# The end of the output stage in another order, and the first chunk of the quantised stage in four slices

## The chip, the cores and the metric

One core of a Trainium2 chip runs the whole program. The metric is device time in microseconds of one execution. Each engine (TensorE or PE, VectorE or DVE, ScalarE or ACT, GpSimd or POOL, SyncE or SP) works through its own list of instructions in order; between engines there are only semaphores, written by hand.

## The reference

Two blocks of a gated transformer run over 1792 rows (8 batches of 224) of width 512. The last two steps of the second block are the ones that matter here:

```python
# end of the second block's attention: project, normalise, add with a gate
out = einsum('bnf,fd->bnd', out, Wout)
out = (out - mu) * rsqrt(var + 1e-6) * ln_scale + ln_bias
x = x + tanh(g_xattn[1]) * out
# quantised feed-forward on layernorm(x)
scale = max(max(abs(y)) / 32767, 1e-12)      # one scale for the whole tensor
y = clip(round(y / scale), -32768, 32767) * scale
up, gate = act_qdq(y @ w_up.T), act_qdq(y @ w_gate.T)   # then sigmoid, products, w_down
```

The scale of `y` is a maximum over all of `y`, so no product of the feed-forward can begin before the last row of `y` is there.

## The kernel before

`phase_attention_out` is the output stage. It goes over 14 row tiles of 128 rows (`NE`, numbered 0 to 13 here). For each tile TensorE multiplies by `Wout` in three passes per product (`three`: the operands are split in a high and a low part). VectorE takes mean and variance from PSUM (L1621, L1625), GpSimd turns them into a factor and an offset (`moments`, L1533 to L1537), ScalarE normalises into `z` (L1581), GpSimd multiplies `z` by the gated layer-norm scale (L1556), VectorE adds `z` to `x` (L1638) and takes the moments of the new `x` (L1640, L1642), GpSimd runs `moments` again, ScalarE writes the normalised `y` (L1595), VectorE takes its largest magnitude (L1631), TensorE transposes `y` (L1663), and ScalarE copies the transpose to `y_all` (L1586). SP stores the new `x` (L1518). The loop is skewed: in turn `e` of 17 an engine works on tile `e` for the first steps, on `e - 1` for the addition, `e - 2` for `y`, and `e - 3` for the transpose and the maximum. Turns 14 to 16 only drain the pipeline. Within a turn the order is written out by hand: ScalarE copies the transpose of tile `e - 3` ahead of writing `y` of tile `e - 2`, and VectorE takes the maximum of tile `e - 3` ahead of the addition of tile `e - 1`. The buffers of `z`, `y` and the small statistics are rings of two.

A barrier of all engines ends the stage. Then `phase_quantised_ffn` begins. SP at once loads the first two weight tiles (`p_land`, L1835). VectorE reduces the maxima to one number, with a TensorE transpose between, and has the inverse scale `iy` with the reciprocal on L1702 (the semaphore `y_steps` then stands at 4). ScalarE first splits off the high part of weight tile 0 (`hi(0, 0, 0)`, L1891, which waits for the load), and then goes over the 4 chunks of 448 columns of `y_all` (each 4 slices `kt` of 448, so 1792 elements per partition): scale and round (L1928), and take the high part `yh` (L1930). VectorE makes the low weight part (`lo(0, 0)`, L2000) and, for each chunk, the low part `yl` (L2072). TensorE's `project` of weight tile 0 waits for `yl` of a chunk, and then runs 12 matmuls of 448 columns for it (4 slices times three passes); ScalarE reads the result from PSUM (L1898). There are 24 weight tiles in all, 4 chunks each.

Of the kernel before, what the change touches and what calls it, by code (L numbers as in the profile page):

```python
# [1460 lines left out]
def phase_attention_out(nc, psum, ident, tg, ymax, y_all, d):  # L1461
# [3 lines left out]
    with Mem(nc, "p5") as m:  # L1465
# [18 lines left out]
        x_new, mv2_ready, rs2_ready, y_ready, max_done = (  # L1484
            s("x_new"), s("mv2_ready"), s("rs2_ready"), s("y_ready"), s("max_done"))
        tr_ready, tr_read = s("tr_ready"), s("tr_read")

        def rows(name, e):
            return d[name][P * e:P * (e + 1), :]

        with nc.Block() as block:
# [32 lines left out]
            @block.gpsimd  # L1524
            def _(pool):
                own = Chain(pool, pool_own)
                nc.gpsimd.memset(nhalf[:, :], -0.5).then_inc(nhalf_ready, 1)
                pool.wait_ge(nhalf_ready, 1)

                def moments(mv, rs, e, eps, done):  # L1530

                    i = e % 2
                    own.step(nc.gpsimd.tensor_scalar(rs[:, i, 0:1], mv[:, i, 1:2], eps, 1.0, ALU.add, ALU.mult))  # L1533
                    own.wait()
                    own.step(nc.gpsimd.tensor_tensor(rs[:, i, 0:1], rs[:, i, 0:1], nhalf[:, :], ALU.pow))
                    own.wait()
                    nc.gpsimd.tensor_scalar(rs[:, i, 1:2], mv[:, i, 0:1], rs[:, i, 0:1], -1.0, ALU.mult, ALU.mult  # L1537
                                            ).then_inc(done, 1)

                def bias(e):  # L1540

                    pool.wait_ge(x_in[e % RX], 16 * (e // RX + 1))
                    nc.gpsimd.tensor_tensor(xt[:, e % RX, :], xt[:, e % RX, :], bias_b[:, :], ALU.add).then_inc(x_biased, 1)

                pool.wait_ge(ln_ready, 2)
                bias(0)
                for e in range(NE + 2):
                    if e < NE:
                        pool.wait_ge(mv1_ready, e + 1)
                        moments(mv1, rs1, e, 1e-6, rs1_ready)  # L1550
                    if e >= 2:
                        pool.wait_ge(mv2_ready, e - 1)
                        moments(mv2, rs2, e - 2, 1e-5, rs2_ready)
                    if e < NE:
                        pool.wait_ge(z_ready, e + 1)
                        nc.gpsimd.tensor_tensor(z[:, e % 2, :], z[:, e % 2, :], scale_b[:, :], ALU.mult).then_inc(z_scaled, 1)  # L1556
                    if e + 1 < NE:
                        bias(e + 1)

            @block.scalar  # L1560
            def _(act):
                def split(e):
                    act.wait_ge(a_in[e % RA], 16 * (e // RA + 1))
                    if e >= RA:
                        act.wait_ge(out_ready, e - RA + 1)
                    nc.scalar.activation(ah[:, e % RA], aland[:, e % RA], ACT.Copy).then_inc(a_hi, 1)

                for kt in range(KI):
                    act.wait_ge(w_in[2 * kt // KI], 16)
                    nc.scalar.activation(wh[:, kt, :], wland[:, kt, :], ACT.Copy).then_inc(w_hi, 1)  # L1570
                    if kt == KI // 2 - 1:
                        split(0)
                split(1)
                for e in range(NE + 3):
# [8 lines left out]
                    if e >= 3:  # L1583
                        k = e - 3
                        act.wait_ge(tr_ready, k + 1)
                        nc.scalar.activation(y_all[:, :, P * k:P * (k + 1)],  # L1586
                                             psum[:, 4 + k % 2, 0:KD * P].rearrange("p (k t) -> p k t", k=KD),
                                             ACT.Copy).then_inc(tr_read, 1)
                    if 2 <= e <= NE + 1:
                        k = e - 2  # L1590
                        act.wait_ge(rs2_ready, k + 1)
                        if k >= 2:
                            act.wait_ge(max_done, k - 1)
                            act.wait_ge(tr_ready, k - 1)
                        nc.scalar.activation(y[:, k % 2, :], xt[:, k % RX, :], ACT.Identity,  # L1595
                                             bias=rs2[:, k % 2, 1:2], scale=rs2[:, k % 2, 0:1]).then_inc(y_ready, 1)

            @block.vector
            def _(dve):
# [15 lines left out]
                dve.wait_ge(const_in, 32)  # L1615
                for tile in (scale_b, bias_b):
                    v.tensor_scalar(tile[:, :], tile[:, :], tg[0:P, 1:2], None, ALU.mult).then_inc(ln_ready, 1)
                for e in range(NE + 3):
                    if e < NE:
                        dve.wait_ge(out_ready, e + 1)  # L1620
# [7 lines left out]
                    if e >= 3:  # L1628
                        k = e - 3
                        dve.wait_ge(y_ready, k + 1)  # L1630
                        v.tensor_reduce(ymax[0:P, k:k + 1], y[:, k % 2, :], AX.X, ALU.max, apply_absolute_value=True  # L1631
                                        ).then_inc(max_done, 1)
                    if 1 <= e <= NE:
                        k = e - 1
                        x = xt[:, k % RX, :]
                        dve.wait_ge(z_scaled, k + 1)
                        dve.wait_ge(x_biased, k + 1)
                        v.tensor_tensor(x, x, z[:, k % 2, :], ALU.add).then_inc(x_new, 1)  # L1638
                        dve.wait_ge(x_new, k + 1)
                        own.step(v.bn_stats(st2[:, k % 2, :], x))  # L1640
                        own.wait()
                        v.bn_aggr(mv2[:, k % 2, :], st2[:, k % 2, :]).then_inc(mv2_ready, 1)  # L1642

            @block.tensor
            def _(pe):
# [65 lines left out]
def phase_quantised_ffn(nc, psum, ident, tg, ymax, y_all, ohi, olo, d):  # L1711
# [12 lines left out]
    with Mem(nc, "p6") as m:  # L1724
# [21 lines left out]
        s = m.sem  # L1746
        w_in, w_hi, w_lo = [s("w_in0"), s("w_in1")], s("w_hi"), s("w_lo")
        y_scaled, y_hi, y_lo = s("y_scaled"), s("y_hi"), s("y_lo")
        o_ready, o_read, g_max, u_max = s("o_ready"), s("o_read"), s("g_max"), s("u_max")
        act_held, dve_held = s("act_held"), s("dve_held")  # L1750
        q_ready, sig_ready, sig_up, sig_rounded, silu_done, g2_max = (
# [60 lines left out]
        def halves(e):  # L1812

            return ((0, KH), (KH, NI1)) if e == 0 else ((0, NI1),)

        def pieces(e):

# [2 lines left out]
        with nc.Block() as block:  # L1820
# [64 lines left out]
            def _(act):  # L1885
# [34 lines left out]

                act.sem_inc(o_read, RB)
                act.sem_inc(o_ready, RB)
                hi(0, 0, 0)
                act.wait_ge(y_steps, 4)
                for c in range(NC):

                    chunk = slice(CH * c, CH * (c + 1))
                    a(y_all[:, :, chunk], y_all[:, :, chunk], ACT.Copy, bias=MAGIC, scale=iy[:, :]).then_inc(y_scaled, 1)  # L1928
                    act.wait_ge(y_scaled, c + 1)
                    a(yh[:, :, chunk], y_all[:, :, chunk], ACT.Copy, bias=-MAGIC).then_inc(y_hi, 1)  # L1930
                with act.Fori(0, NI1 // 2) as i:
# [5 lines left out]
                act.wait_ge(y_lo, NC)  # L1937
                for n in range(NI1):
                    e = NI1 + n
                    if n + 1 < NI1:  # L1940
# [54 lines left out]
            def _(dve):  # L1995
# [69 lines left out]

                dve.sem_inc(w_lo, 2)
                y_vector(dve)
                lo(0, 0)
                for c in range(NC):
                    chunk = slice(CH * c, CH * (c + 1))  # L2070
                    dve.wait_ge(y_hi, c + 1)
                    v.scalar_tensor_tensor(out=yl[:, :, chunk], in0=y_all[:, :, chunk], scalar=-MAGIC,  # L2072
                                           in1=f(yh[:, :, chunk]), op0=ALU.add, op1=ALU.subtract).then_inc(y_lo, 1)
# [59 lines left out]
            def _(pe):  # L2133
                y_tensor(pe)

                def project(e, par, c):
                    pe.wait_ge(y_lo, c + 1)
                    pe.wait_ge(o_read, e * NC + c + 1)
                    for kt in range(KD):
                        chunk = slice(CH * c, CH * (c + 1))  # L2140
                        ins = three(nc, psum[:, NC * par + c, 0:CH], wh[:, par, kt, :], wl[:, par, kt, :],
                                    yh[:, kt, chunk], yl[:, kt, chunk], kt == 0, kt == KD - 1)
# [2 lines left out]
                with pe.Fori(0, NI1 // 2) as i:  # L2145
                    for par in (0, 1):
                        e = i * 2 + par
                        pe.wait_ge(w_lo, e + 1 + 2)
                        for c in range(NC):
                            project(e, par, c)  # L2150
                for n in range(NI1):
                    e = NI1 + n
                    pe.wait_ge(w_lo, e + 1 + 2)
# [97 lines left out]
```

## Time and profile before

| | us |
|---|---|
| time, median of 3 runs | 2704.45 (2703.76 to 2705.07) |
| time of the profiled execution | 2708.21 |
| its span | 2706.4 |
| PE busy | 2545.0 (94%) |
| DVE busy | 1796.2 (66%) |
| ACT busy | 1355.0 (50%) |
| POOL busy | 460.2 (17%) |

The span is counted from the first instruction to the last. A time such as 2282.74 is a place in this span. A busy share is an average over stages that have different limits: TensorE is busy for 94% of the span, but it stands nearly still between about 2270 and 2292.6 us, where the output stage drains and the quantised stage starts. That stretch is what the change touches.

### The profile page before, as it was taken

Reading aid. Unit: us, or ns where it says so; the run is one execution under the profiler, and the core shown is the slowest. Engines: PE = TensorE matmul, PEld = TensorE weight load, DVE = VectorE, ACT = ScalarE, POOL = GpSimd, SP = SyncE. Lnnn points to the kernel's source line nnn. Section 1 sums busy time; section 2 is a strip of 40 time slices with the busy share of each in tenths; the row PEclk is TensorE's granted clock in tenths of the full one; section 3 lists DMA queues with packets and bytes.
Section 4 is the critical chain, followed back from the end, with each engine's and each line's share of the span. In section 5 each row is a group of like instructions: output and inputs, shape, how many; then the busy total and the mean of one; then the engine's idle time right before and its main releaser. Section 6 shows DMA issues by size and latency. Waiting matters only on the chain. (4 is left out here: it accounts for less than half of the span.)

```text
span 2706.4 us, 46044 instructions
## 1 busy us (share of the span) xinstructions
PE 2545.0 (94%) x16219; PEld 2374.3 (88%) x16219; DVE 1796.2 (66%) x2963; ACT 1355.0 (50%) x2358; POOL 460.2 (17%) x741
## 2 busy tenths in 40 slices
PE   5899999989999999999999999999999777998589
PEld 4688889989999999999999999999999765997567
DVE  9777775347666777677766666776766555339864
ACT  5421112345555555555655555655555435347764
POOL 3110100001111111111111111111111156016000
PEclk8899999999999999999999999999999888999889
DMA  6522232452222232222232222222222062012553
GB/s 197 183 70 87 81 102 101 140 165 74 80 72 78 83 111 68 83 73 75 76 106 81 72 78 81 80 74 78 73 80 64 6 184 86 27 38 91 227 151 112
DMA packets 199926, 256.51 MB, mean 95 GB/s; under 512 B 12139, under 2 KB 165739, under 8 KB 199780
## 3 DMA queue, kind: packets, MB, share of 16 engines
q1 hardware_dynamic: 191588, 247.25, 30.3%
q10 hardware_dynamic: 8192, 7.35, 0.8%
q8 instruction: 86, 1.41, 0.2%
q14 instruction: 60, 0.49, 0.1%
HBM read 204.74 MB, written 49.81 MB: 94 GB/s over the span
## 5 line engine op out<-in xcount | busy, mean ns | idle before, releaser
L1255 ACT ACTIVATE p_p<-psum,p_negm 112x751 f32<-112x751 f32 x256 | 225.0, 884 | 313.3 <-DVE p_negm L1324 313.3
L1305 DVE TENSOR_TENSOR p_kt<-psum,p_kt 64x376 fp32r<-64x376 f32 (+1 forms) x256 | 140.1, 547 | 209.5 <-ACT p_kt L1238 207.7
L1199 POOL TENSOR_TENSOR p_hold<-p_rinv 112x1 f32<-112x1 f32 x256 | 49.9, 195 | 1330.6 <-DVE p_rinv L1331 1330.5
L1336 DVE TENSOR_TENSOR p_pt<-psum,p_pt 125x448 fp32r<-125x448 f32 (+1 forms) x384 | 226.9, 618 | 12.9 <-ACT p_pt L1263 9.3
L1200 POOL TENSOR_SCALAR p_p<-p_p,p_rinv 112x751 f32<-112x751 f32 x256 | 234.1, 914 | 0.0
L1324 DVE TENSOR_REDUCE p_negm<-psum 112x1 f32<-112x751 f32 x256 | 227.5, 928 | 9.3 <-issue 4.6
L133 PE MATMUL psum<-kv_wh,p_ch 128*125 128x256 f32 x768 | 223.9, 291 | 0.9 <-DVE p_kt L1305 0.9
L133 PE MATMUL psum<-kv_wh,kv_ch 128*125 128x256 f32 x768 | 218.3, 284 | 1.2 <-DVE p_kt L1305 1.2
L135 PE MATMUL psum<-kv_wh,p_cl 128*125 128x256 f32 x768 | 216.1, 281 | 0.0
L134 PE MATMUL psum<-kv_wl,p_ch 128*125 128x256 f32 x768 | 216.0, 281 | 0.0
L135 PE MATMUL psum<-kv_wh,kv_cl 128*125 128x256 f32 x768 | 215.1, 280 | 0.0
L134 PE MATMUL psum<-kv_wl,kv_ch 128*125 128x256 f32 x768 | 215.1, 280 | 0.0
L1238 ACT ACTIVATE p_kt<-psum 64x376 fp32r<-64x376 f32 (+1 forms) x256 | 122.5, 479 | 178.9 <-PE psum L135 177.2
L1433 PE MATMUL psum<-all_ident,p_p 112*125 112x112 f32 (+1 forms) x1536 | 202.6, 268 | 5.6 <-POOL p_p L1200 4.7
L1263 ACT ACTIVATE p_pt<-psum 125x448 fp32r<-125x448 f32 (+1 forms) x384 | 196.0, 547 | 9.9 <-PE psum L1433 4.8
L1433 PEld LDWEIGHTS psum<-all_ident,p_p 112*125 112x125 f32 (+1 forms) x1536 | 191.6, 175 | 9.7 <-POOL p_p L1200 4.9
L1444 PE MATMUL psum<-p_pt,p_v 125*128 125x448 f32 (+1 forms) x768 | 185.4, 378 | 9.7 <-DVE p_pt L1336 9.7
L782 ACT ACTIVATE p_hf<-psum,p_b 128x256 f32<-128x256 f32 x112 | 53.4, 477 | 260.8 <-PE psum L135 260.0
L133 PE MATMUL psum<-kv_ch,kv_wh 128*128 128x376 f32 x512 | 172.2, 336 | 5.3 <-DVEq L1351 5.3
L1418 PE MATMUL psum<-p_kt,p_qh 128*112 128x512 f32 (+1 forms) x512 | 173.8, 353 | 3.3 <-issue 3.3
L133 PE MATMUL psum<-p_ch,kv_wh 128*128 128x374 f32 x512 | 173.0, 338 | 0.0
L135 PE MATMUL psum<-kv_ch,kv_wl 128*128 128x376 f32 x512 | 172.6, 337 | 0.0
(294 smaller groups left out, 7497.1 us busy)
## 6 DMA issues: line engine op xcount, KB each, us to landing
kv_land<-in_ctx_t SPq DMA_DIRECT2D x256, 376.0 KB, 3.3
p_q<-scratch_qT SPq DMA_DIRECT2D x64, 224.0 KB
p_sq<-in_w_q SPq DMA_DIRECT2D x24, 384.0 KB, 3.6
scratch_wdq<-p_st SPq DMA_DIRECT2D x24, 384.0 KB, 2.6
scratch_upT<-all_y_all SPq DMA_DIRECT2D x10, 896.0 KB, 4.8
kv_wland<-in_wkv SPq DMA_DIRECT2D x8, 1024.0 KB, 8.7
p_ctxn<-in_ctx SPq DMA_DIRECT2D x8, 896.0 KB, 8.3
kv_x<-scratch_x SPq DMA_DIRECT2D x14, 512.0 KB, 3.8
```

The costliest lines, as they stand in the source:

```text
L133: nc.tensor.matmul(out, a_hi, b_hi, start=first, stop=False)
L134: nc.tensor.matmul(out, a_hi, b_lo, start=False, stop=False)
L135: return nc.tensor.matmul(out, a_lo, b_hi, start=False, stop=last)
L1200: nc.gpsimd.tensor_scalar(p[:, n % 4, 0:MK], p[:, n % 4, 0:MK], rinv[:, n % 4:n % 4 + 1], 1.0, ALU.mult, ALU.mult).then_inc(norm_done, 1)
L1255: nc.scalar.activation(p[:, n % 4, 0:MK], psum[0:TT, 2 * i:2 * i + 2, :].rearrange("p a n -> p (a n)")[:, 0:MK], ACT.Exp, bias=negm[:, n % ...
L1263: nc.scalar.activation(half_of_p(rows, h, c, 0), turned(rows, c), ACT.Copy).then_inc(at_hi, 1)
L1305: ins = v.tensor_tensor(kt_[DH:P, 1 - par, 2 * j + e, t0:t1], bank[DH * e:DH * (e + 1), 0:t1 - t0], f(kt_[0:DH, 1 - par, 2 * j + e, t0:t1] ...
L1324: v.tensor_reduce(negm[:, n % 4:n % 4 + 1], psum[0:TT, 2 * i:2 * i + 2, :].rearrange("p a n -> p (a n)")[:, 0:MK], AX.X, ALU.max, negate=T ...
L1336: v.tensor_tensor(half_of_p(rows, h, c, 1), turned(rows, c), f(half_of_p(rows, h, c, 0)), ALU.subtract).then_inc(at_done, 1)
L1418: nc.tensor.matmul(out, qh[:, par, h, cols], kt_[:, par, h, BK * b:c1], start=True, stop=False)
L1433: ins = nc.tensor.transpose(psum[0:rows, 4 + c % 2, at:at + TT], p[:, (2 * h + i) % 4, r0:r0 + rows], ident[0:TT, 0:TT])
L1444: ins = nc.tensor.matmul(psum[:, 5, 0:2 * S], v_[0:rows, par, t, h, :], pt[0:rows, slot, t % 2].rearrange("p a t -> p (a t)"), start=t == ...
```

## The change

Output stage:

- Of the last tile, `z` is multiplied by the scale on VectorE, right ahead of its addition, and no longer on GpSimd.
- In VectorE's turns 13 to 16 the maximum of `y` comes behind the addition and the moments of `x`.
- In ScalarE's turns 14 to 16 `y` is written ahead of the copy of the transpose.
- GpSimd waits in turns 14 and 15 for `y` of an earlier tile before it overwrites the small ring that this `y` reads.

Quantised stage:

- ScalarE begins with slices 0 and 1 of chunk 0, each scaled and split by itself, then splits weight tile 0, then takes slices 2 and 3. After that it does chunk 2 whole, and of chunk 3 the scaling.
- VectorE scales and splits chunk 1 by itself, and takes the high part of chunk 3. All low parts stay with it; those of chunk 0 come in four slices, with the low weight part behind the second.
- TensorE waits slice by slice in chunk 0 of weight tile 0, with waits that stand in the loop over pairs of weight tiles and so run at each even gate tile.

```diff
 # GpSimd, output stage
                     if e >= 2:
                         pool.wait_ge(mv2_ready, e - 1)
+                        if e >= NE:
+                            pool.wait_ge(y_ready, e - 3)
                         moments(mv2, rs2, e - 2, 1e-5, rs2_ready)
-                    if e < NE:
+                    if e < NE - 1:
                         pool.wait_ge(z_ready, e + 1)
 # VectorE, output stage
+                    if 3 <= e < NE - 1:
+                        top(e - 3)
                     if 1 <= e <= NE:
                         k = e - 1
                         x = xt[:, k % RX, :]
-                        dve.wait_ge(z_scaled, k + 1)
+                        if k < NE - 1:
+                            dve.wait_ge(z_scaled, k + 1)
+                        else:
+                            dve.wait_ge(z_ready, NE)
+                            v.tensor_tensor(z[:, k % 2, :], z[:, k % 2, :], scale_b[:, :], ALU.mult).then_inc(z_last, 1)
+                            dve.wait_ge(z_last, 1)
...
+                        if k == NE - 1:
+                            dve.wait_ge(rs2_ready, k - 1)
                         v.bn_aggr(mv2[:, k % 2, :], st2[:, k % 2, :]).then_inc(mv2_ready, 1)
+                    if e >= NE - 1:
+                        top(e - 3)
 # ScalarE, quantised stage
-                hi(0, 0, 0)
                 act.wait_ge(y_steps, 4)
-                for c in range(NC):
-                    chunk = slice(CH * c, CH * (c + 1))
-                    a(y_all[:, :, chunk], y_all[:, :, chunk], ACT.Copy, bias=MAGIC, scale=iy[:, :]).then_inc(y_scaled, 1)
-                    act.wait_ge(y_scaled, c + 1)
-                    a(yh[:, :, chunk], y_all[:, :, chunk], ACT.Copy, bias=-MAGIC).then_inc(y_hi, 1)
+                for kt in range(KD):
+                    if kt == 2:
+                        hi(0, 0, 0)
+                    y_scale(y_part(0, kt))
+                    y_high(y_part(0, kt), kt + 1)
+                y_scale(y_part(2))
+                y_high(y_part(2), KD + 1)
+                y_scale(y_part(3))
 # VectorE, quantised stage
+                dve.wait_ge(y_steps, 4)
+                v.tensor_scalar(y_all[y_part(1)], y_all[y_part(1)], iy[:, :], MAGIC, ALU.mult, ALU.add).then_inc(y_scaled_v, 1)
+                for kt in range(KD):
+                    if kt == 2:
+                        lo(0, 0)
+                        dve.wait_ge(y_scaled_v, 1)
+                        y_high(y_part(1), 1)
+                    dve.wait_ge(y_hi, kt + 1)
+                    y_low(y_part(0, kt))
+                y_low(y_part(1))
+                dve.wait_ge(y_hi, KD + 1)
+                y_low(y_part(2))
+                dve.wait_ge(y_scaled, KD + 2)
+                y_high(y_part(3), 2)
+                y_low(y_part(3))
 # TensorE, quantised stage
-                def project(e, par, c):
-                    pe.wait_ge(y_lo, c + 1)
+                def project(e, par, c, first=False):
+                    pe.wait_ge(y_lo, 1 if first else KD + c)
                     pe.wait_ge(o_read, e * NC + c + 1)
                     for kt in range(KD):
+                        if first and kt:
+                            pe.wait_ge(y_lo, kt + 1)
```

Here `y_part(c, kt)` is slice `kt` of chunk `c` (the whole chunk without `kt`); `y_scale` and `y_high` of ScalarE are the two activations of before on such a part; VectorE's `y_high` is a `tensor_scalar` that adds `-MAGIC`, and its `y_low` the `scalar_tensor_tensor` of L2072.

## Rows read from the trace of the kernel before

**Rows 1.** Chain that ended last, 2282 to 2306: start, length, what.

```profile
2282.74 3.51 DMA p_land<-scratch_wdq
...
2286.27 0.63 ACT p_wh L1891
...
2292.61 0.73 PE psum L133
...
2305.43 0.20 PE psum L133
```

**Rows 2.** Stretches: length, busy (count) PE, PEld, DVE, ACT, POOL, granted clock, DMA.

```profile
2296.00:2298.00 2.00, 2.00 (x7) 1.74 (x6) 0.84 (x1) 2.00 (x2) 0.00 (x0) 0.50 0.00 0
2298.00:2300.00 2.00, 2.00 (x11) 1.83 (x10) 1.18 (x1) 1.97 (x2) 0.00 (x0) 0.98 0.00 0
```

**Rows 3.** Timeline, ScalarE: start, length, instruction, [idle before, releaser].

```profile
2272.51 0.78 ACT L1581 ACTIVATE p_z<-psum,p_rs 128x512 f32<-128x512 f32 x1 [3.15 <-POOL p_rs L1537]
...
2279.22 0.80 ACT L1595 ACTIVATE p_y<-p_xt,p_rs 128x512 f32<-128x512 f32 x1
2281.23 0.60 ACT L1586 ACTIVATE all_y_all<-psum 128x512 f32<-128x512 f32 x1 [1.20 <-PE psum L1663]
```

**Rows 4.** Timeline, TensorE, the last transposes of the output stage.

```profile
2280.08 1.11 PE L1663 MATMUL psum<-all_ident,p_y 128*128 128x128 f32 x4 [1.39 <-ACT p_y L1595]
```

**Rows 5.** Timeline, VectorE, tiles 7 to 13 of the output stage.

```profile
2265.45 0.74 DVE L1638 TENSOR_TENSOR p_xt<-p_xt,p_z 128x512 f32<-128x512 f32 x1
...
2271.09 0.65 DVE L1631 TENSOR_REDUCE all_ymax<-p_y 128x1 f32<-128x512 f32 x1
2271.66 0.68 DVE L1638 TENSOR_TENSOR p_xt<-p_xt,p_z 128x512 f32<-128x512 f32 x1
...
2275.23 0.68 DVE L1638 TENSOR_TENSOR p_xt<-p_xt,p_z 128x512 f32<-128x512 f32 x1
...
2276.67 0.18 DVE L1642 BATCH_NORM_AGGREGATE p_mv<-p_st 128x2 f32<-128x6 f32 x1
```

**Rows 6.** Timeline, GpSimd, the same stretch.

```profile
2265.72 0.51 POOL L1533 TENSOR_SCALAR p_rs<-p_mv 128x1 f32<-128x1 f32 x1
...
2271.27 0.19 POOL L1533 TENSOR_SCALAR p_rs<-p_mv 128x1 f32<-128x1 f32 x1 [0.29 <-DVE p_mv L1625]
...
2273.70 1.27 POOL L1556 TENSOR_TENSOR p_z<-p_z,p_scale_b 128x512 f32<-128x512 f32 x1
...
2275.33 0.98 POOL L1535 TENSOR_TENSOR p_rs<-p_rs,p_nhalf 128x1 f32<-128x1 f32 x1
```

**Rows 7.** Timeline, VectorE, the inverse scale of y.

```profile
2284.13 0.16 DVE L1702 RECIPROCAL p_iy<-p_sy 128x1 f32<-128x1 f32 x1
```

**Rows 8.** Groups by line and shape, ScalarE: busy, mean ns, idle before.

```profile
L1928 ACT ACTIVATE all_y_all<-all_y_all,p_iy 128x1792 f32<-128x1792 f32 x4 | 7.1, 1774 | 0.0
L1930 ACT ACTIVATE p_yh<-all_y_all 128x1792 fp32r<-128x1792 f32 x4 | 6.8, 1698 | 0.1
L1983 ACT ACTIVATE p_late<-p_pr,p_io 128x768 f32<-128x768 f32 x2 | 1.9, 927 | 1.0 <-DVE p_tgo L2115 1.0
L1987 ACT ACTIVATE all_ohi<-p_late 128x768 fp32r<-128x768 f32 x2 | 1.7, 843 | 0.1
```

**Rows 9.** Groups by line and shape, VectorE.

```profile
L2072 DVE SCALAR_TENSOR_TENSOR p_yl<-all_y_all,p_yh 128x1792 fp32r<-128x1792 f32 x4 | 8.1, 2026 | 6.8 <-ACT p_yh L1930 6.8
L2055 DVE SCALAR_TENSOR_TENSOR all_olo<-p_late,all_ohi 128x768 fp32r<-128x768 f32 x2 | 1.9, 950 | 0.0
L867 DVE TENSOR_SCALAR p_sq<-p_sq 128x768 f32<-128x768 f32 x24 | 13.2, 552 | 0.0
L472 DVE TENSOR_SCALAR p_plug<-p_plug 128x448 f32<-128x448 f32 x4 | 1.6, 394 | 0.1
```

**Rows 10.** Stretches around the start of the last product.

```profile
2590.00:2594.00 4.00, 1.66 (x8) 1.04 (x6) 1.58 (x1) 2.35 (x2) 0.00 (x0) 1.00 0.72 197
2596.00:2598.00 2.00, 2.00 (x7) 1.54 (x6) 0.51 (x1) 1.97 (x2) 0.00 (x0) 0.50 0.31 118
```

More of the change, by code:

```diff
@@ L1486, in phase_attention_out @@
         tr_ready, tr_read = s("tr_ready"), s("tr_read")
+        z_last = s("z_last")
         def rows(name, e):
@@ L1573, in _, with transposed @@
                 split(1)
+                def transposed(k):
+                    act.wait_ge(tr_ready, k + 1)
+                    nc.scalar.activation(y_all[:, :, P * k:P * (k + 1)],
+                                         psum[:, 4 + k % 2, 0:KD * P].rearrange("p (k t) -> p k t", k=KD),
+                                         ACT.Copy).then_inc(tr_read, 1)
                 for e in range(NE + 3):
@@ L1582, in _ @@
                                              bias=rs1[:, e % 2, 1:2], scale=rs1[:, e % 2, 0:1]).then_inc(z_ready, 1)
[L1583 to L1588, printed above, removed]
+                    if 3 <= e < NE:
+                        transposed(e - 3)
                     if 2 <= e <= NE + 1:
@@ L1596, in _ @@
                                              bias=rs2[:, k % 2, 1:2], scale=rs2[:, k % 2, 0:1]).then_inc(y_ready, 1)
+                    if e >= NE:
+                        transposed(e - 3)
             @block.vector
@@ L1617, in _, with top @@
                     v.tensor_scalar(tile[:, :], tile[:, :], tg[0:P, 1:2], None, ALU.mult).then_inc(ln_ready, 1)
+                def top(k):
+                    dve.wait_ge(y_ready, k + 1)
+                    v.tensor_reduce(ymax[0:P, k:k + 1], y[:, k % 2, :], AX.X, ALU.max, apply_absolute_value=True
+                                    ).then_inc(max_done, 1)
                 for e in range(NE + 3):
@@ L1627, in _ @@
                             split(e + 2)
[L1628 to L1632, printed above, removed]
+                    if 3 <= e < NE - 1:
+                        top(e - 3)
                     if 1 <= e <= NE:
@@ L1748, in phase_quantised_ffn @@
         y_scaled, y_hi, y_lo = s("y_scaled"), s("y_hi"), s("y_lo")
+        y_scaled_v, y_hi_v = s("y_scaled_v"), s("y_hi_v")
         o_ready, o_read, g_max, u_max = s("o_ready"), s("o_read"), s("g_max"), s("u_max")
@@ L1814, in halves, with y_part @@
             return ((0, KH), (KH, NI1)) if e == 0 else ((0, NI1),)
+        def y_part(c, kt=None):
+            return (slice(None), slice(0, KD) if kt is None else slice(kt, kt + 1), slice(CH * c, CH * (c + 1)))
         def pieces(e):
@@ L1922, in _, with y_scale, y_high @@
                 act.sem_inc(o_ready, RB)
-                hi(0, 0, 0)
-                act.wait_ge(y_steps, 4)
-                for c in range(NC):
-                    chunk = slice(CH * c, CH * (c + 1))
-                    a(y_all[:, :, chunk], y_all[:, :, chunk], ACT.Copy, bias=MAGIC, scale=iy[:, :]).then_inc(y_scaled, 1)
-                    act.wait_ge(y_scaled, c + 1)
-                    a(yh[:, :, chunk], y_all[:, :, chunk], ACT.Copy, bias=-MAGIC).then_inc(y_hi, 1)
+                def y_scale(part):
+                    a(y_all[part], y_all[part], ACT.Copy, bias=MAGIC, scale=iy[:, :]).then_inc(y_scaled, 1)
+                def y_high(part, n):
+                    act.wait_ge(y_scaled, n)
+                    a(yh[part], y_all[part], ACT.Copy, bias=-MAGIC).then_inc(y_hi, 1)
+                act.wait_ge(y_steps, 4)
+                for kt in range(KD):
[6 more added lines that the diff above has]
+                y_scale(y_part(3))
                 with act.Fori(0, NI1 // 2) as i:
@@ L1936, in _ @@
                 act.wait_ge(g_steps, 4)
-                act.wait_ge(y_lo, NC)
+                act.wait_ge(y_lo, KD + NC - 1)
                 for n in range(NI1):
@@ L2067, in _, with y_high, y_low @@
                 y_vector(dve)
[L2068 to L2073, printed above, removed]
+                def y_high(part, n):
+                    v.tensor_scalar(yh[part], y_all[part], -MAGIC, None, ALU.add).then_inc(y_hi_v, 1)
+                    dve.wait_ge(y_hi_v, n)
+                def y_low(part):
+                    v.scalar_tensor_tensor(out=yl[part], in0=y_all[part], scalar=-MAGIC, in1=f(yh[part]),
+                                           op0=ALU.add, op1=ALU.subtract).then_inc(y_lo, 1)
+                dve.wait_ge(y_steps, 4)
[13 more added lines that the diff above has]
+                y_low(y_part(3))
                 with dve.Fori(0, NI1 // 2) as i:
@@ L2149, in _ @@
                         for c in range(NC):
-                            project(e, par, c)
+                            project(e, par, c, par == 0 and c == 0)
                 for n in range(NI1):
```

## The prediction

> **What bounds the kernel now.** Four views were read in this order. The page's slices show TensorE full nearly everywhere except where a stage changes. The chain that ended last shows what fills the gap ahead of the quantised stage [rows 1]: the load of the first weights lands 3.51 us after 2282.74, at 2286.25; then come the weight split, the scaling and the high part of a whole chunk on ScalarE and its low part on VectorE, and TensorE begins at 2292.61. From there to the second weight tile at 2305.43 the chain lies on TensorE. The stretches show what the matmuls cost there: the granted clock is 0.50 of full (1.2 GHz) up to 2298 and then 0.98, nearly all 2.4 GHz [rows 2]. A matmul of 448 columns takes 448 / 1.2 = 0.373 at the slow level, and 0.20 at 2305.43 [rows 1]; from 2292.61 to about 2298.1 that is 15 of the first 48 at the slow level. The timelines show the drain ahead of the barrier: ScalarE's last copy starts at 2281.23 behind the transposes of TensorE and ends at 2281.83 [rows 3, 4]; the weight load starts 0.91 later, behind the barrier. Whatever this stretch gives back should reach the end, for everything behind it starts from these places.
>
> **The output stage.** ScalarE's copy of tile 13 follows y of tile 13 (2279.22, 0.80) and the four transposes (2280.08, 1.11) [rows 3, 4]. So the question is when y of tile 13 can start.
>
> *Added and removed:* VectorE multiplies z of tile 13, a tensor_tensor of 0.68 as its additions are [rows 5], in place of GpSimd's multiply of 1.27 [rows 6]. *Moved:* the maximum of tile 10 (0.65 at 2271.09) goes behind the addition of tile 12, which so starts at 2271.09 and not at 2271.66 [rows 5]. The maximum of tile 11, which stood ahead of the addition of tile 13, also goes behind. On ScalarE y of tile 12 no longer waits behind the copy of tile 11.
>
> VectorE's additions now fall on other instructions of GpSimd. The trace shows what that costs: while an addition ran from 2265.45 to 2266.19, a small GpSimd operation that otherwise takes 0.19 took 0.51 and ended with it; one beside the addition at 2275.23 took 0.98 and ended 0.40 behind that one's end [rows 5, 6]. The Trainium skill (SBUF — State Buffer, "Who interferes with whom") says that a VectorE instruction with two SBUF inputs and a GpSimd instruction that reads SBUF shut each other out, the later one waiting out the whole of the earlier. The rows just named agree; by the rule VectorE's new multiply would also wait for the GpSimd operation that is then in its last 0.07, and the tail below would be 1.7 and not 1.8.
>
> By the rows: the addition of tile 12 from 2271.09 to 2271.77 holds the moments that started at 2271.27 until 2271.82 (0.36 later). z of tile 13, which started at 2272.51, starts at about 2272.86 and ends at 2273.64. VectorE multiplies until 2274.35, adds until 2275.06, and has the moments 0.94 later (the distance from 2275.91 to 2276.85 in [rows 5]), at 2276.0. GpSimd's three operations took 1.24 from 2271.27 to the z that waited for them [rows 3, 6]; those of tile 12, held twice, end at 2276.15, and those of tile 13 at 2277.45. y of tile 12 runs from 2276.2, the copy of tile 11 behind it to 2277.5, and y of tile 13 from 2277.45 to 2278.25. Transposes until 2279.45, copy until 2280.05: **1.8 us earlier** than 2281.83. With no collision at all it is 2.1 to 2.2; with one more addition caught in full (0.4), 1.4. The new waits of GpSimd (y of tiles 10 and 11) are met before they are reached; behind them stand the moments of tiles 12 and 13 alone, for which y waits. Behind VectorE's new wait for z of tile 13 stands the maximum of tile 11, which nobody needs before y of tile 13. SP's last store of x moves forward with the addition. The maximum of tile 13 (0.65) runs beside the transposes as before.
>
> **The quantised stage**, in the old places, before the 1.8 is taken off. iy is ready at 2284.29 [rows 7]; ScalarE had waited on to 2286.25 for the weights. The durations of slices: scaling takes 1.774 for 1792 elements and 0.927 for 768, so 0.66 for 448; the high part 1.698 and 0.843, so 0.575 [rows 8]; the low part 2.026 and 0.950, so 0.61 [rows 9]. VectorE's new tensor_scalar of 1792: 0.552 for 768 and 0.394 for 448 [rows 9] give 1.06. With its output in fp32r no row shows it. Bounds: 1.06, and 2.03, the rate of the L2072 row; the row that shares its operation and memory decides for 1.06. Hand-overs between instructions are taken as nothing.
>
> - ScalarE: slices 0 and 1 from 2284.33 to 2286.80 (2 × 1.235); the weights have landed by then; weight split 0.63 [rows 1], to 2287.43; slices 2 and 3 to 2289.89, with their high parts at 2288.66 and 2289.89; chunk 2 to 2293.36; the scaling of chunk 3 to 2295.13.
> - VectorE: chunk 1 scaled by 2285.4; low slices by 2286.2 and 2287.4; low weights (0.68, as the tensor_tensor of 512 in [rows 5]) at 2288.1; high part of chunk 1 to 2289.16; low slices 2 and 3 at 2289.77 and 2290.50; low chunk 1 at 2292.53; low chunk 2 at 2295.39 (it waited for 2293.36); high chunk 3 to 2296.45, its low part at 2298.48.
> - TensorE needed 0.23 from a low part (about 2292.38) to its first matmul at 2292.61; now 2288.1 + 0.25 gives 2288.35 instead of 2292.61. Slices come every 1.12 at the slow level (3 × 0.373), each later than its low part is ready, so there is no gap: chunk 0 ends at 2292.8. If the clock rises again after 15 matmuls, 36 take 15 × 0.373 + 21 × 0.207 = 9.9, to 2298.25. Chunk 3 then waits for VectorE until 2298.7 and ends 12 × 0.2025 = 2.45 later, at 2301.15.
>
> Before it was 2305.43: **4.3 us earlier**. TensorE's start is no longer what decides; VectorE is, and that leaves 0.45 of slack for the clock. If both tensor_scalars take 2.03, chunk 3 starts at 2299.7 and ends at 2302.15, so 3.3; with the hand-overs seen between ScalarE's instructions the chain may be 0.3 shorter, so 4.6. The second weight split on both engines comes behind these steps and ends near 2299.2 (2298.48 + 0.68), before TensorE needs it. ScalarE's first PSUM read waits at most to 2295.8, and the other four banks are free until then. The extra TensorE waits at even gate tiles, 18 in all, are long met in all but the first. Of the 12.82 from 2292.61 to 2305.43 [rows 1], 15 × 0.373 + 33 × 0.2025 = 12.28 are matmuls and 0.36 is the first one's length above 0.373, so the three chunk boundaries in it cost at most 0.06 each: the waits cost between nothing and 1.1, and I take nothing, as the matmuls queue ahead.
>
> The sum is 1.8 + 4.3 = 6.1: 2708.21 − 6.1 = 2702.1 for the profiled execution. That execution was 3.76 above the median of the runs, so on the median 2704.45 − 6.1 = **2698.3**.
>
> **The rivals.**
>
> *Single rate.* The fp32r output keeps the tensor_scalar at 2.03: 1.8 + 3.3 = 5.1, so 2699.3. For it: no row has that output with this operation. Against it: both f32 rows run at the higher rate.
>
> *GpSimd is held longer.* The tail gives only 0 to 1 (0.5), as each of the three small operations of two tiles is caught: 4.8, so 2699.6. For it: three VectorE instructions with two SBUF inputs now follow within 4 us of each other. Against it: between them stand the moments, in which GpSimd ran at 0.19.
>
> *The clock stays low* (slower). TensorE starts earlier, but is fed in pieces, and the first two weight tiles run at 0.373: 2288.35 + 96 × 0.373 = 2324.2 against 2305.43 + 48 × 0.2025 = 2315.15, so 9.0 lost there, 1.8 won: 2711.7. It decides where the rise comes 38 matmuls later than the 15 of today (6.55 of gain and slack over 0.17 each). For it: at 2590 to 2594 TensorE worked 1.66 us in 4, and from 2596, though full again, it had only 0.50 [rows 10]. Against it: that pause was over 2 us, and here no wait is above 0.5. The Trainium skill (TensorE: Matmul & The Clock Gate, "HAM oscillation — how this bites in real kernels") says that waits between groups of matmuls can put the clock down again and again; by that rule it is this rival's 2711.7. No run here has slices this close.
>
> *Nothing moves.* The barrier or the first weights hold the start, and VectorE's new work eats the rest: 2704.4. Against it: the weights land 0.55 before ScalarE asks for them.
>
> **How the numbers follow.** Forecast 0.62, single rate 0.13, GpSimd 0.13, clock 0.05, nothing 0.07. A measurement of this kernel can tell about 0.2%, 5.4 us, from no change: the edge is at 2699.05. The forecast's own range is 2696.6 to 2699.6 (4.3 and 1.8 with 0.3 and 0.4 on either side, up to 1.1 for the waits, and 0.6 for the spread of the runs); 0.57 of its 0.62 lie below the edge, with 0.03 from each of the next two: faster 0.63. Same 0.32, slower 0.05 (the clock). The range, 2695.9 to 2701.0, takes in the first three.
>
> **What would show it.** In the trace after: the last copy of the output stage 1.8 us nearer to the start of the last `Wout` matmul, and y of tile 13 ahead of the copy of tile 12. The first scaling straight behind the reciprocal, and the weight split between slices 1 and 2 with no wait for the load. A tensor_scalar of 1792 near 1.06, or 2.03 for the single rate. The first matmul of the quantised stage 4.1 behind the reciprocal's end (before 8.3), one wait of TensorE for the last low part, and the second weight tile 16.9 behind the reciprocal's end (before 21.1). The granted clock up again within some 6 us of TensorE's start. The forecast is wrong if TensorE starts early and ends its first weight tile no earlier, or if GpSimd's moments of tile 13 end no earlier.

## The result, and the profile after

The changed kernel took 2699.65 us (median; 2696.64 to 2703.72), the kernel before 2706.66 (2702.5 to 2709.55) on the same chip. The ratio is 0.9976, with a 95% interval of 0.9969 to 0.9982: 6.5 us less, between 4.9 and 8.4. The forecast was 6.1 less and 2698.3, and the time lies in its range of 2695.9 to 2701.0. That the gain is above 0.2% (5.4 us) is likely and not certain, since the interval reaches below it.

The two profiled executions lie 10.35 us apart (2708.21 and 2697.86; a span of 2696.1 after), more than the change gave. To see what belongs to the change, two marks are used in all traces: the start of the last variance that VectorE takes from PSUM (tile 13, L1621 before, L1633 after), behind which the drain of the output stage begins, and the end of the reciprocal (L1702, L1720 after). First the mark of the kernel before, whose row was not shown yet, in the timeline of VectorE:

```profile
2270.26 0.70 DVE L1621 BATCH_NORM_STATS2 p_st<-psum 128x6 f32<-128x512 f32 x1 [3.13 <-PE psum L135]
```

The changed kernel, timeline of VectorE:

```profile
2267.09 0.70 DVE L1633 BATCH_NORM_STATS2 p_st<-psum 128x6 f32<-128x512 f32 x1 [3.11 <-PE psum L135]
...
2267.93 0.67 DVE L1652 TENSOR_TENSOR p_xt<-p_xt,p_z 128x512 f32<-128x512 f32 x1
...
2270.48 0.69 DVE L1649 TENSOR_TENSOR p_z<-p_z,p_scale_b 128x512 f32<-128x512 f32 x1 [0.37 <-ACT p_z L1590]
2271.21 0.69 DVE L1652 TENSOR_TENSOR p_xt<-p_xt,p_z 128x512 f32<-128x512 f32 x1
...
2279.18 0.17 DVE L1720 RECIPROCAL p_iy<-p_sy 128x1 f32<-128x1 f32 x1
2279.45 1.15 DVE L2110 TENSOR_SCALAR all_y_all<-all_y_all,p_iy 128x1792 f32<-128x1792 f32 x1
...
2283.00 1.09 DVE L2102 TENSOR_SCALAR p_yh<-all_y_all 128x1792 fp32r<-128x1792 f32 x1
```

The changed kernel, timeline of GpSimd:

```profile
2268.10 0.55 POOL L1534 TENSOR_SCALAR p_rs<-p_mv 128x1 f32<-128x1 f32 x1 [0.26 <-DVE p_mv L1637]
...
2270.00 0.55 POOL L1536 TENSOR_TENSOR p_rs<-p_rs,p_nhalf 128x1 f32<-128x1 f32 x1
2270.65 0.66 POOL L1538 TENSOR_SCALAR p_rs<-p_mv,p_rs 128x1 f32<-128x1 f32 x1
2271.39 0.56 POOL L1534 TENSOR_SCALAR p_rs<-p_mv 128x1 f32<-128x1 f32 x1
```

The changed kernel, timeline of ScalarE (the rows that answer to [rows 3], then the start of the quantised stage):

```profile
2269.68 0.78 ACT L1590 ACTIVATE p_z<-psum,p_rs 128x512 f32<-128x512 f32 x1 [3.46 <-POOL p_rs L1538]
...
2274.25 0.81 ACT L1600 ACTIVATE p_y<-p_xt,p_rs 128x512 f32<-128x512 f32 x1
...
2276.27 0.60 ACT L1579 ACTIVATE all_y_all<-psum 128x512 f32<-128x512 f32 x1 [0.67 <-PE psum L1681]
2279.38 0.67 ACT L1948 ACTIVATE all_y_all<-all_y_all,p_iy 128x448 f32<-128x448 f32 x1 [2.51 <-DVE p_iy L1720]
...
2281.73 0.61 ACT L1914 ACTIVATE p_wh<-p_land 128x512 fp32r<-128x512 f32 x1
```

The changed kernel, timeline of TensorE:

```profile
2283.21 0.74 PE L133 MATMUL psum<-p_yh,p_wh 128*128 128x448 f32 x1 [4.59 <-DVE p_wl L2032]
...
2287.86 0.54 PE L133 MATMUL psum<-p_yh,p_wh 128*128 128x448 f32 x1
2288.23 0.37 PE L134 MATMUL psum<-p_yl,p_wh 128*128 128x448 f32 x1
...
2293.34 0.47 PE L133 MATMUL psum<-p_yh,p_wh 128*128 128x448 f32 x1 [0.28 <-DVE p_yl L2106]
```

The changed kernel, chain that ended last (start, length, what), to set beside [rows 1]:

```profile
2288.12 2.02 DVE p_yl L2106
2290.14 1.02 DVE p_yh L2102
...
2291.18 2.04 DVE p_yl L2106
...
2293.34 0.47 PE psum L133
...
2296.04 0.20 PE psum L133
...
2408.06 0.30 DVE p_g_all L1710
```

The chain of the kernel before, at the first matmul of chunk 3 and behind all gate tiles:

```profile
2302.76 0.45 PE psum L133
...
2417.45 0.30 DVE p_g_all L1692
```

Read with the marks, the 10.35 us fall apart like this:

| stretch | before | after | less |
|---|---|---|---|
| start of the span to the last variance of tile 13 | 2270.26 | 2267.09 | 3.17 |
| to the end of ScalarE's last copy | 11.57 | 9.78 | **1.79** |
| to the end of the reciprocal | 2.46 | 2.48 | −0.02 |
| to the second weight tile on the chain | 21.14 | 16.69 | **4.45** |
| to the end of the gate tiles (the start of `p_g_all` on the chain) | 112.02 | 112.02 | 0.00 |
| the rest, and what lies around the span | 290.76 | 289.80 | 0.96 |

The change holds the second and the fourth row: 6.24 us. The first row lies ahead of it. That the last is not its doing either is a question for the runs below.

### The profile page after: what moved, and what is told of

It reads as the page before. It is cut to its first block and busy times, and to the rows that moved or that the text cites. A ratio compares the mean times of both kernels' runs of the same rounds, so it can differ in the third digit from the quotient of the medians.

```text
span 2696.1 us, 46057 instructions
## 1 busy us (share of the span) xinstructions
PE 2538.4 (94%) x16219; PEld 2367.5 (88%) x16219; DVE 1800.1 (67%) x2970; ACT 1349.7 (50%) x2361; POOL 459.0 (17%) x740
```

## The experiments

Each kernel has one profile, and the distances are taken from the same two marks. The kernels between the two halves and the three edits together ran once each, so of these only the distances are compared. "Copy" is the distance from the last variance of tile 13 to the end of the last copy, "tile 1" that from the end of the reciprocal to the second weight tile on the chain.

| kernel | copy | tile 1 |
|---|---|---|
| before | 11.57 | 21.14 |
| after | 9.78 | 16.69 |
| output stage alone | 9.79 | 21.31 |
| quantised stage alone | 11.59 | 16.79 |
| maximum back ahead of the addition | 9.46 | 16.70 |
| multiply back on GpSimd | 10.73 | 16.71 |
| chunk 0 in one piece | 9.77 | 18.29 |
| weights split first | 9.80 | 18.88 |
| slices without sharing | 9.79 | 20.45 |
| high parts changed around | 9.78 | 16.26 |
| small matmuls in the wait | 9.79 | 17.52 |
| three edits together | 9.46 | 16.27 |

**The two halves, each alone.** The function of the one stage was taken from the kernel after, that of the other from the kernel before (told in words here):

```diff
-phase_attention_out, phase_quantised_ffn   # both of before
+phase_attention_out of after, phase_quantised_ffn of before   # output stage alone
+phase_attention_out of before, phase_quantised_ffn of after   # quantised stage alone
```

> Only the output stage is changed. Theory (the two halves add up): from the start of the last variance of tile 13 in PSUM to the end of ScalarE's last copy 9.78 us as in the changed kernel (11.57 before); from the end of the reciprocal to the second weight tile 21.1 as before; time 1.8 us below the kernel before (ratio 0.9993). Rival (the rest behind the first weight tile, 0.96 us shorter in the changed kernel's profile, belongs to the change and comes with either half): 2.3 or more below.

> Only the start of the quantised stage is changed. Theory: 11.57 in the output stage as before, 16.7 from the reciprocal's end to the second weight tile as in the changed kernel, time 4.45 us below the kernel before (ratio 0.9984). Rival (the rest behind belongs to the change): 5.0 or more below.

The ratios were 0.9999 (0.9990 to 1.0008) for the output stage alone and 0.9985 (0.9975 to 0.9995) for the quantised stage alone: 0.3 us (2.2 more to 2.7 less) and 4.1 us (1.4 to 6.8 less). The expected 1.8 and 4.45 lie in both intervals, but a time does not settle 1.8 us. The distances do. The output stage alone, timeline, a row of VectorE and one of ScalarE:

```profile
2269.46 0.70 DVE L1633 BATCH_NORM_STATS2 p_st<-psum 128x6 f32<-128x512 f32 x1 [3.07 <-PE psum L135]
...
2278.65 0.60 ACT L1579 ACTIVATE all_y_all<-psum 128x512 f32<-128x512 f32 x1 [0.67 <-PE psum L1681]
```

The copy ends 9.79 behind the mark, and tile 1 stays at 21.31; in the other half they are 11.59 and 16.79. So the halves add up. With the quantised stage alone one line on the chain is new:

```profile
2281.93 3.97 DMA p_land<-scratch_wdq
```

The first weights landed at 2285.90 there, just when ScalarE had done its two slices, so the slack that the forecast gave this load (0.55) was used up; tile 1 came 0.10 later than after.

The rival had each half bring part of the 0.96 behind the first weight tile. From the second weight tile to the end of the span it was 401.0 us in the profile of before, 402.9 with the output stage alone, and 397.9 to 401.4 in the ten profiles with the new start of the quantised stage. The two with the old start lie high, but they are only two, and the stretch varies by itself: with the output stage alone and with the weights split first the gate tiles took 114.2 us and not 112.0, at a granted clock of 1.00 either way. The times lean the other way: against the kernel before, the output stage alone, the quantised stage alone, the whole change and the three edits together gained 0.3, 4.1, 6.5 and 5.7, where the two distances alone give 1.6, 4.3, 6.2 and 7.0. A share of the rest is not shown, and one of up to about 1 us is not excluded; what makes the rest vary stays open.

**The maximum of tile 10 ahead of the addition of tile 12 again.**

```diff
-                    if 3 <= e < NE - 1:
+                    if 3 <= e < NE:
                         top(e - 3)
...
-                    if e >= NE - 1:
+                    if e >= NE:
                         top(e - 3)
```

> The changed kernel, with VectorE's maximum of tile 10 ahead of the addition of tile 12 again. Theory (the addition that was moved forward holds GpSimd's first small operation and with it z of tile 13): that operation takes 0.19 and not 0.55, z of tile 13 starts 2.25 us behind the start of the last variance (2.59 in the changed kernel), and the last copy ends at 9.4 instead of 9.78. Rival (the order of the additions is what gains, the shared port costs nothing that counts): the addition comes 0.57 later, and the copy ends at 9.8 to 10.3.

Timeline of this kernel, rows of VectorE, GpSimd and ScalarE:

```profile
2272.98 0.70 DVE L1633 BATCH_NORM_STATS2 p_st<-psum 128x6 f32<-128x512 f32 x1 [3.11 <-PE psum L135]
...
2273.99 0.19 POOL L1534 TENSOR_SCALAR p_rs<-p_mv 128x1 f32<-128x1 f32 x1 [0.25 <-DVE p_mv L1637]
...
2275.23 0.78 ACT L1590 ACTIVATE p_z<-psum,p_rs 128x512 f32<-128x512 f32 x1 [3.13 <-POOL p_rs L1538]
...
2281.84 0.60 ACT L1579 ACTIVATE all_y_all<-psum 128x512 f32<-128x512 f32 x1 [0.68 <-PE psum L1681]
```

The first small operation of GpSimd is back at 0.19 (0.55 after), z starts 2.25 behind the mark (2.59 after), and the copy ends at 9.46 although the addition of tile 12 comes 0.56 later. That addition, moved forward, cost 0.32 and gained nothing. The theory stands.

This profile shows one thing more, in its chain (the quantised stage is that of the changed kernel):

```profile
2288.79 0.74 PE psum L133
...
2301.62 0.20 PE psum L133
```

Here 15 matmuls ran at the slow level (13 in the changed kernel), from one start to the next. The chain lies on TensorE from its first product to the second weight tile, with no wait for VectorE's last low part, and still tile 1 comes at 16.70.

**The multiply on GpSimd again, the new order kept.**

```diff
-                    if e < NE - 1:
+                    if e < NE:
                         pool.wait_ge(z_ready, e + 1)
...
-                        if k < NE - 1:
-                            dve.wait_ge(z_scaled, k + 1)
-                        else:
-                            dve.wait_ge(z_ready, NE)
-                            v.tensor_tensor(z[:, k % 2, :], ...).then_inc(z_last, 1)
-                            dve.wait_ge(z_last, 1)
+                        dve.wait_ge(z_scaled, k + 1)
```

> The changed kernel, with z of tile 13 multiplied on GpSimd again and all of the new order kept. Theory (the multiply on VectorE is worth about 1.0 of the 1.8, the order the rest): GpSimd multiplies behind the moments of tile 11 until about 5.1 us behind the start of the last variance, and the last copy ends at 10.8. Rival (the new order alone gives the gain, the engine of the multiply does not matter): 9.8 to 10.0.

Timeline of this kernel, a row of GpSimd and one of VectorE:

```profile
2271.42 1.26 POOL L1559 TENSOR_TENSOR p_z<-p_z,p_scale_b 128x512 f32<-128x512 f32 x1
...
2272.72 0.69 DVE L1647 TENSOR_TENSOR p_xt<-p_xt,p_z 128x512 f32<-128x512 f32 x1 [2.05 <-POOL p_z L1559]
```

VectorE stands 2.05 us for GpSimd, and the copy ends at 10.73. Against the 11.57 of before the order alone is worth 0.84, the multiply on VectorE 0.95.

**Chunk 0 in one piece, sharing kept.** ScalarE's part of the edit; VectorE takes one low part for the chunk, and TensorE one wait.

```diff
-                for kt in range(KD):
-                    if kt == 2:
-                        hi(0, 0, 0)
-                    y_scale(y_part(0, kt))
-                    y_high(y_part(0, kt), kt + 1)
+                y_scale(y_part(0))
+                y_high(y_part(0), 1)
+                hi(0, 0, 0)
```

> The changed kernel with chunk 0 in one piece again (sharing with VectorE kept). Theory (TensorE, which begins at the slow clock, sets the end when it begins late): it begins about 6.3 us behind the reciprocal's end (3.9 in the changed kernel), runs its first 36 matmuls in about 9.9, and reaches the second weight tile at 18.8 (16.7 in the changed kernel, 21.1 before). Rival (VectorE's last low part decides alone, so slices are worth little): its last low part ends near 14.3 and the second weight tile comes at 17.1.

Timeline of TensorE, then the chain:

```profile
2285.09 0.73 PE L133 MATMUL psum<-p_yh,p_wh 128*128 128x448 f32 x1 [7.06 <-DVE p_wl L2030]
```

```profile
2297.03 0.20 PE psum L133
```

TensorE begins 6.35 behind the reciprocal and reaches tile 1 at 18.29, 1.6 later than after. From there on it has no wait at all: it is the bound, and VectorE's last low part was ready at 14.28. The 18.8 expected was 0.5 too late; that 11 and not 13 matmuls ran at the slow level explains 0.34 of it (two times 0.17). That number changes from execution to execution (below), so with 13 the slices would have been worth some 1.9, an estimate, and not 1.6.

**The weights split first.** `hi(0, 0, 0)` stands ahead of the slices on ScalarE, and `lo(0, 0)` ahead of the low parts on VectorE (ScalarE's part is shown).

```diff
+                hi(0, 0, 0)
                 act.wait_ge(y_steps, 4)
                 for kt in range(KD):
-                    if kt == 2:
-                        hi(0, 0, 0)
```

> The changed kernel with the split of weight tile 0 ahead of all slices again. Theory (ScalarE then stands until the load lands, 1.9 us behind the reciprocal, and all its work on y comes later by that): second weight tile at 18.6 against 16.7. Rival (the order is covered by VectorE's and TensorE's own work): 16.7 to 17.2.

The chain of this kernel:

```profile
2277.03 3.71 DMA p_land<-scratch_wdq
...
2297.46 0.21 PE psum L133
```

The load is back on the chain: the weights landed 2.16 behind the reciprocal (1.9 expected), and tile 1 comes at 18.88. The place of the weight split is worth 2.2 us.

**Slices, but all scaling and high parts on ScalarE.** ScalarE's part of the edit; VectorE keeps the low parts alone.

```diff
-                y_scale(y_part(2))
-                y_high(y_part(2), KD + 1)
-                y_scale(y_part(3))
+                for c in (1, 2, 3):
+                    y_scale(y_part(c))
+                    y_high(y_part(c), KD + c)
```

> The changed kernel with slices of chunk 0, but the scaling and the high parts of chunks 1 to 3 all on ScalarE as before. Theory (sharing carries most of the gain at the start): VectorE's last low part ends near 17.7 and the second weight tile comes at 20.3, so only 0.8 of the 4.4 is left. Rival (TensorE's early start carries it): 17.5 or less.

Timeline of TensorE, then its stretches (columns as in [rows 2]), then the chain:

```profile
2289.51 0.53 PE L133 MATMUL psum<-p_yh,p_wh 128*128 128x448 f32 x1 [2.59 <-DVE p_yl L2106]
```

```profile
2286.00:2287.00 1.00, 0.93 (x4) 0.50 (x2) 0.00 (x0) 1.00 (x1) 0.00 (x0) 0.82 0.00 0
2287.00:2290.00 3.00, 0.49 (x2) 0.46 (x3) 2.03 (x1) 2.97 (x3) 0.00 (x0) 0.96 0.00 0
2290.00:2293.00 3.00, 3.00 (x10) 2.69 (x9) 2.03 (x1) 2.97 (x3) 0.00 (x0) 0.50 0.00 0
```

```profile
2294.17 2.04 DVE p_yl L2106
```

Tile 1 comes at 20.45: without sharing only 0.7 of the 4.45 is left, although TensorE begins as early (3.87) as after. The stretches show something more. TensorE's clock had risen, then TensorE stood 2.59 us for chunk 1, and from 2290 it ran at 0.50 again. That cost nothing here: VectorE's last low part ended at 17.62 (17.7 expected), and chunk 3 still waited for it.

**High parts changed around.** VectorE takes that of chunk 2, ScalarE that of chunk 3 (ScalarE's part is shown).

```diff
                 y_scale(y_part(2))
-                y_high(y_part(2), KD + 1)
                 y_scale(y_part(3))
+                y_high(y_part(3), KD + 2)
```

> The changed kernel, with VectorE taking the high part of chunk 2 and ScalarE that of chunk 3 (changed around). VectorE then has no wait and its last low part ends near 13.0 behind the reciprocal's end instead of 13.9. Theory (TensorE's slow first matmuls end at nearly the same place): second weight tile at 16.4, 0.3 earlier only. Rival, and the step of the forecast (VectorE alone decides): 15.8, 0.9 earlier.

The chain of this kernel:

```profile
2293.97 2.04 DVE p_yl L2106
...
2296.13 0.46 PE psum L133
...
2301.26 0.20 PE psum L133
```

VectorE's last low part ends at 12.93, 0.93 earlier, and tile 1 comes only 0.43 earlier, at 16.26. That is nearer to the theory's number, but not for its reason: the chain goes through the low part of chunk 2 (11.01 behind the reciprocal; 10.79 in the changed kernel), behind which TensorE works off chunks 2 and 3 without a pause. The clock had risen here after 11 matmuls, and TensorE waited for that low part, so its slow level does not hold the end. The run with all three edits, in which TensorE's clock was up from the first product, gives the same end.

**Small matmuls in TensorE's wait, and the three edits together.**

```diff
                 y_tensor(pe)
+                filler = ident[:, :].bitcast(BF16)
+                for _ in range(20):
+                    nc.tensor.matmul(psum[:, 6, 0:2 * P], filler[:, 0:P], filler, start=True, stop=True)
```

> The changed kernel, with 20 small matmuls on the identity (into a PSUM bank that nothing reads before it is rewritten) between the transpose of the maxima and TensorE's first product, so that it works through the wait of 4.6 us. If they bring the clock up earlier, fewer than the 13 first matmuls run at the slow level. Theory (VectorE's last low part sets the start of chunk 3 in the changed kernel, by 0.3): TensorE only waits longer for it, and the second weight tile comes at 16.7 as in the changed kernel, at most 0.1 earlier. Rival (TensorE's slow matmuls set the pace of the start): 14.9 to 16.0.

> Three edits on the changed kernel together: the maximum of tile 10 ahead of the addition again, the high parts of chunks 2 and 3 changed around, and the small matmuls that fill TensorE's wait. Theory: the last copy at 9.46, VectorE's last low part at 12.9 behind the reciprocal's end, chunk 3 right behind it, second weight tile at 15.6; 1.4 us below the changed kernel, 7.6 below the kernel before (ratio 0.9972). Rival (the early clock does not hold until the products begin, so TensorE's slow matmuls stay): 16.2, 0.8 below the changed kernel.

The changed kernel with the small matmuls: the chain, then a stretch at TensorE's first products.

```profile
2280.82 4.71 DMA p_land<-scratch_wdq
...
2297.20 0.46 PE psum L133
```

```profile
2285.00:2287.00 2.00, 0.54 (x5) 0.22 (x3) 1.30 (x3) 1.42 (x3) 0.00 (x0) 1.00 0.04 9
```

The small matmuls brought the clock up before the first product. But tile 1 came at 17.52, outside both what the theory and what the rival expected. In this execution the weights took 4.71 to land, and ScalarE's weight split began 3.18 behind the reciprocal instead of 2.38. Without these 0.80 the 17.52 would be 16.72, an estimate, against 16.69 at the slow clock. What speaks more plainly is the same quantised start in other profiles: with 10, 11, 13 and 15 matmuls at the slow level (the quantised stage alone, the multiply on GpSimd, the changed kernel, the maximum back) tile 1 came at 16.79, 16.71, 16.69 and 16.70. So up to 15 slow matmuls cost nothing that counts. With 15 the chain already lay on TensorE; what more of them would cost no run shows.

With the three edits together, timeline of TensorE (the first matmuls of chunks 1 and 2):

```profile
2284.93 0.47 PE L133 MATMUL psum<-p_yh,p_wh 128*128 128x448 f32 x1 [1.13 <-DVE p_yl L2106]
2287.99 0.46 PE L133 MATMUL psum<-p_yh,p_wh 128*128 128x448 f32 x1 [0.36 <-DVE p_yl L2106]
```

The copy ended at 9.46, as expected, but tile 1 came at 16.27 and not at 15.6: as the high parts changed around alone gave. The rival had that number for a wrong reason, since the first products did run at the full clock. The expectation overlooked that chunks 2 and 3 take 24 matmuls, 4.9 us, behind the low part of chunk 2: from 11.14, the second row, 24 × 0.203 and the 0.26 by which its first matmul is longer make 16.27. The ratio to the kernel before is 0.9979 (0.9970 to 0.9988), 5.7 us less (3.2 to 8.1). By the distances it is 0.74 us ahead of the changed kernel (0.32 and 0.42), which the times don't show.

## Why the prediction was right, point by point

- **The drain of the output stage, 1.8.** Measured 1.79, along the path that was written down: GpSimd's first small operation held by the addition (0.36 later forecast, 0.34 measured at z), one operation each of tiles 11 and 12 held behind it (0.66 and 0.56), y of tile 13 at 7.19 behind the mark in the forecast and at 7.16 in the trace. With the maximum back ahead of the addition, the hold goes and 0.32 comes back. The Trainium skill (SBUF — State Buffer, "Who interferes with whom") has the pair of ports held for a whole instruction; for GpSimd's operations the traces agree, at 0.55 to 0.66 where they otherwise take 0.19 to 0.27. In the other direction they show no wait: VectorE's multiply began at 2270.48, right behind z's end at 2270.46, while GpSimd's operation from 2270.00 had 0.07 to go, and took 0.69. So the 1.7 that the forecast worked out by the rule did not come, though 0.07 is little to tell it by.
- **The start of the quantised stage, 4.3.** Measured 4.45. The slices took 0.65 to 0.67 and 0.58 (forecast 0.66 and 0.575), the low slices 0.62 to 0.63 (0.61). TensorE began 3.86 behind the reciprocal (4.06), and VectorE's last low part ended at 13.86 (14.19). These 0.33 are the hand-overs of ScalarE, which had been taken as nothing with 0.3 in hand: its next instruction starts some 0.1 before the one ahead ends (2280.56 against 2280.66), and chunk 2's high part ended at 8.74 and not at 9.07. Against that stands a term that the forecast left out: the first matmul of chunk 3, behind a wait, is 0.27 longer on the chain (0.47) than one of 0.20. So 4.3 came close partly because two small errors offset each other.
- **Single rate.** Did not happen: the tensor_scalar with an fp32r output took 1.09. The one that scales took 1.15, so 1.06 was low for both, by 0.03 and 0.09.
- **What sets the end.** VectorE's last low part does in the changed kernel, as forecast. TensorE stood 0.28 for it by the trace's idle time, and 0.44 from start to start, as the forecast's 0.45 was counted. That slack hangs on when the clock rises: with 15 slow matmuls, in the run with the maximum back, the chain lay on TensorE. The forecast had not looked at what comes next: once that part is 0.93 earlier, chunk 2's low part holds the end, and 0.43 is all there is.
- **The clock stays low.** Did not happen: it rose after 13 matmuls (15 forecast from the kernel before, where from one start to the next it was 14 and part of a 15th), and in other runs of the same start after 10 to 15. The run without sharing shows that the clock can be lost here, behind a pause of 2.59 us in place of 0.28; even there it did not set the end. The Trainium skill (TensorE: Matmul & The Clock Gate, "HAM oscillation — how this bites in real kernels") describes this loss of the clock between groups of matmuls; the row at 2290 agrees, with 0.50.
- **The waits in the loop, nothing to 1.1.** Nothing: from the second weight tile to the end of the gate tiles both kernels took 112.02 us. The forecast had taken three chunk boundaries of the kernel before at 0.06 each. The chain shows one: the first matmul of chunk 3 took 0.45 at 2302.76, behind a low part that ended at 2302.61. So VectorE held chunk 3 by some 0.25 in the kernel before too, and the sum fitted because one slow matmul too many was counted.
- **The first weights land 0.55 ahead.** ScalarE did not wait for them in the changed kernel. With the quantised stage alone the slack was gone, and in the run with the small matmuls it was short by 0.69: this step had a margin that held only in some executions.
- **The size of the whole.** 6.24 in the profile, 6.5 (4.9 to 8.4) by the times, 6.1 forecast. The median of the runs after is 1.35 above the forecast, which was set on 2704.45, the median of three runs. Over 20 runs the kernel before stands at 2706.66, 2.2 higher, so the 0.6 for the spread of the runs was too little. The time lies just above the edge of what the forecast gave its own mechanism (2696.6 to 2699.6), and inside the range because that took in two rivals as well.

## What to carry to other kernels

Between two stages that TensorE fills, write down the chain engine by engine and see whose last step ends last; moving work pays until another engine's does. Here leaving out sharing lost 3.8 of the 4.45, the place of the weight split 2.2, and the slices 1.6. These are more than the whole together, so the three lean on one another and don't add up. An instruction that is moved forward can hold another engine: one of the moves here cost 0.32 and brought nothing. Gains of a few us in a kernel whose executions vary by several are read from distances between marks in the trace, not from single times.

## What the runs showed of the hardware

- Two loads of 256 KB issued together let the first be used 3.51 us after its issue in the kernel before, 3.97 with the quantised stage alone, and 4.71 in the run with the small matmuls. A slack of some 0.5 behind such a load was used up in the second and cost 0.80 in the third.
- A small GpSimd operation beside a VectorE instruction with two inputs in SBUF took 0.55 to 0.66 in place of 0.19 to 0.27, and ended within 0.15 behind it.
- TensorE's clock rose after 10, 11, 13 and 15 matmuls of 448 columns in four profiles of the same quantised start.
- In the run without sharing TensorE paused for 2.59 us; the granted clock was 0.96 in the stretch of that pause (2287 to 2290) and 0.50 in the next, for about ten more matmuls of 0.37 us. In the run with the three edits, waits of 1.13 and 0.36 left it at 1.00.
- Twenty bfloat16 matmuls on a constant, in a wait that was idle anyway, brought the clock to 1.00 for the first products. Here that bought nothing.
